# Graph attention in two layers: the exponential's offset as a negated reduce, the last normalisation on ScalarE, and a new order on every engine

### What does this kernel compute?

```python
# layer 0: 6 heads of 64
q, k, v = heads(x @ Wq + bq), heads(x @ Wk + bk), heads(x @ Wv + bv)
probs = softmax(q @ k.T / 8 + where(adj, 0, -9e15))
x = layernorm(x + concat(probs @ v) @ Wf + bf)
# layer 1: 12 heads of 32
h = einsum('bnd,ade->bane', x, W); th = tanh(h)
attn = leaky(th @ w_src + (th @ w_dst).T, 0.2)
attn = softmax(where(adj, attn, -999))
f = elu(concat(attn @ h + b))
gate = sigmoid(x @ H_w.T + H_b)
x = layernorm(x + gate * f + (1 - gate) * x)
```

### What was edited?

Three things. The offset was `z_max * -1 + log(16384)` by a `tensor_scalar`; now `z_max` has a second column that is filled once with -log(16384), and a `tensor_reduce` adds the two columns and negates the sum. The last normalisation was (y2 - mean) * rstd by a `tensor_scalar` of VectorE over 384 columns; now VectorE computes -mean * rstd for each row (`shift_norm1`, one column), and ScalarE computes rstd * y2 + shift over 384 columns. The step lists of all five engines are in a new order, with new PSUM banks. Among others, the maxima and the offset of graph 1 move from the end of a turn to the head of the next, and `z_copy` and `z_exponent` of ScalarE move to the end of the turn; the lists of VectorE and ScalarE are given in full below, with GpSimd's; those of TensorE and SyncE are left out.

```diff
@@ -132,10 +132,10 @@
 
 
 
-GEN_USERS = ("v0", "qk2", "qk1", "h0", "pr0", "ctx1", "h1", "qk0", "ct1", "v1", "f0", "pr1", "pt00", "pt01", "sdt", "g0", "f1", "ctx0", "g1", "ct0", "pt10", "pt11")
-ZP_USERS = ("z1", "sc0", "sc1", "z0")
-LATE_USERS = {"f0": 1, "h1": 1, "g0": 1, "f1": 1, "sdt": 1, "z0": 1, "ctx1": 1, "pr0": 1, "ct1": 1, "z1": 2, "g1": 1, "pr1": 1, "h0": 1}
-BANKS = {"h1": 3, "qk0": 2, "f1": 3, "sdt": 3, "pt00": 1, "pt01": 2, "ctx0": 2, "pt10": 4, "pt11": 1, "ct0": 2, "pr0": 1, "ct1": 4, "g1": 3, "pr1": 4, "qk1": 3, "qk2": 4, "v1": 1, "h0": 2}
+GEN_USERS = ("qk1", "qk2", "h0", "ctx1", "qk0", "h1", "pr0", "v0", "ct1", "v1", "f0", "sdt", "pr1", "pt00", "pt01", "g0", "f1", "ctx0", "pt10", "g1", "pt11", "ct0")
+ZP_USERS = ("sc0", "sc1", "z0", "z1")
+LATE_USERS = {"f0": 1, "h1": 1, "g0": 1, "f1": 1, "sdt": 1, "z0": 1, "ctx1": 1, "pr0": 1, "ct1": 1, "z1": 1, "g1": 1, "pr1": 1, "h0": 1}
+BANKS = {"f0": 4, "h1": 2, "g0": 3, "qk0": 1, "f1": 2, "sdt": 1, "pt00": 1, "pt01": 4, "ctx0": 1, "pt10": 2, "pt11": 4, "ct0": 1, "ctx1": 2, "v0": 3, "pr0": 4, "ct1": 2, "pr1": 2, "qk1": 3, "h0": 4}
 
 
 def bank_of(user):
@@ -235,7 +235,7 @@
 
         dst_row = sb("dst_row", [128, 2, H1, N], BF16)
         z = sb("z", [128, 2, H1 * N])
-        z_max = sb("z_max", [128, 2, H1])
+        z_max = sb("z_max", [128, 2, H1, 2])
         z_off = sb("z_off", [128, 2, H1])
         p1_hi = sb("p1_hi", [128, 2, H1 * N], F16)
         p1_lo = sb("p1_lo", [128, 2, H1 * N], F16)
@@ -249,6 +249,7 @@
         stats2 = sb("stats2", [128, 2, 6])
         moments2 = sb("moments2", [128, 2, 2])
         rstd2 = sb("rstd2", [128, 2, 1])
+        shift1 = sb("shift1", [128, 2, 1])
         out_tile = sb("out_tile", [128, 2, D])
 
         gen = [ctx.enter_context(nc.psum_tensor(f"gen{i}", [128, 512], F32)) for i in range(5)]
...
@@ -849,6 +851,13 @@
                     act.activation(f_neg[:, g, :], f_neg[:, g, :], ACT.Exp, bias=elu_top[:, :], scale=1 / X1_SCALE)\
                         .then_inc(f_exp[g].sem, 1)
 
+                def norm1(g):
+                    act.wait_ge(norm1_shift[g].sem, now(norm1_shift[g]))
+
+                    act.wait_ge(stored[g].sem, prev(stored[g]))
+                    act.activation(out_tile[:, g, :], y2[:, g, :], ACT.Identity, bias=shift1[:, g, :],
+                                   scale=rstd2[:, g, :]).then_inc(out_ready[g].sem, 1)
+
                 def next_x_high():
                     act.wait_ge(xt_loaded.sem, now(xt_loaded))
                     for j in range(C):
@@ -859,46 +868,48 @@
                     act.activation(xt_hi[:, :, :].rearrange("p c n -> p (c n)"),
                                    xt_raw[:, :, :].rearrange("p c n -> p (c n)"), ACT.Copy).then_inc(xt_hi_made.sem, 2)
 
-                turn.step(0, value_part1, 0)
-                turn.later(1, gate_tanh, 1)
-                turn.later(1, z_copy, 1)
-                turn.later(1, z_exponent, 0)
+                turn.late(1, hidden_tanh, 0)
+                turn.later(1, weights1_high, 0)
                 turn.step(0, queries_keys, 1)
-                turn.later(1, weights1_high, 0)
-                turn.late(1, hidden_tanh, 0)
                 turn.step(0, queries_keys, 2)
-                turn.later(1, z_exponent, 1)
-                turn.late(1, hidden_tanh, 1)
                 turn.step(0, queries_keys, 0)
                 turn.step(0, later_weight, "Wf")
+                turn.late(1, hidden_tanh, 1)
+                turn.later(1, z_exponent, 1)
+                turn.later(1, weights1_high, 1)
                 turn.late(0, context_high, 1)
-                turn.later(1, weights1_high, 1)
-                turn.later(1, gate_quarter, 0)
-                turn.step(0, value_part1, 1)
-                turn.step(0, value_part2, 0)
+                turn.step(0, value_part1, 0)
                 turn.step(-1, next_x_high)
-                turn.late(1, hidden_part1, 0)
+                turn.late(1, source_target_copy)
                 turn.step(0, scores_exp, 0)
                 turn.step(0, heads_spread, 0)
                 turn.step(0, heads_spread, 1)
                 turn.late(2, elu_exp, 0)
+                turn.step(0, value_part2, 0)
+                turn.step(0, value_part1, 1)
                 turn.step(0, weights0_high, 0, 0)
-                turn.late(1, source_target_copy)
+                turn.later(1, gate_quarter, 0)
                 turn.step(0, weights0_high, 0, 1)
-                turn.step(0, value_part2, 1)
                 turn.later(1, gate_quarter, 1)
-                turn.late(1, gate_tanh, 0)
+                turn.late(1, hidden_part1, 0)
                 turn.step(0, scores_exp, 1)
                 turn.step(0, later_weight, "W1")
                 turn.step(0, later_weight, "Hw")
+                turn.late(1, hidden_part1, 1)
                 turn.late(2, elu_exp, 1)
                 turn.late(1, z_copy, 0)
+                turn.late(1, gate_tanh, 0)
                 turn.step(1, first_high, 0)
+                turn.step(0, value_part2, 1)
                 turn.step(0, weights0_high, 1, 0)
+                turn.step(0, weights0_high, 1, 1)
+                turn.late(1, gate_tanh, 1)
                 turn.step(1, first_high, 1)
-                turn.late(1, hidden_part1, 1)
                 turn.step(0, context_high, 0)
-                turn.step(0, weights0_high, 1, 1)
+                turn.late(1, z_copy, 1)
+                turn.late(1, z_exponent, 0)
+                turn.late(2, norm1, 0)
+                turn.late(2, norm1, 1)
 
             turns(act, passed, body, first_weights)
 
@@ -918,6 +929,7 @@
             dve.memset(ones_bf[:, :], 1.0)
             dve.memset(dst_row[:, :, :, :], 0.0)
             dve.memset(elu_top[:, :], math.log(X1_SCALE))
+            dve.memset(z_max[:, :, :, 1], -math.log(PSCALE))
             dve.memset(half_neg[:, :], -0.5).then_inc(fills_ready.sem, 1)
             def weight_low(n):
                 dve.wait_ge(w_hi_ready[n].sem, 1)
@@ -1181,13 +1193,13 @@
                     dve.wait_ge(z_leaky[g].sem, now(z_leaky[g]))
 
                     dve.wait_ge(z_offset[g].sem, prev(z_offset[g]))
-                    dve.tensor_reduce(z_max[:, g, :], z[:, g, :].rearrange("p (a n) -> p a n", a=H1),
+                    dve.tensor_reduce(z_max[:, g, :, 0], z[:, g, :].rearrange("p (a n) -> p a n", a=H1),
                                       AX.X, ALU.max).then_inc(z_maxed[g].sem, 1)
 
                 def z_offsets(g):
                     dve.wait_ge(z_maxed[g].sem, now(z_maxed[g]))
                     dve.wait_ge(z_exp[g].sem, prev(z_exp[g]))
-                    dve.tensor_scalar(z_off[:, g, :], z_max[:, g, :], -1.0, math.log(PSCALE), ALU.mult, ALU.add)\
+                    dve.tensor_reduce(z_off[:, g, :], z_max[:, g, :, :], AX.X, ALU.add, negate=True)\
                         .then_inc(z_offset[g].sem, 1)
 
                 def features_inverse(g):
@@ -1233,77 +1245,77 @@
                     dve.tensor_scalar(rstd2[:, :, :], moments2[:, :, 1:2], EPS / 4 * X1_SCALE ** 2, None, ALU.add)\
                         .then_inc(y2_var.sem, 2)
 
-                def norm1(g):
+                def shift_norm1(g):
                     dve.wait_ge(y2_rstd.sem, now(y2_rstd))
 
-                    dve.wait_ge(stored[g].sem, prev(stored[g]))
-                    dve.tensor_scalar(out_tile[:, g, :], y2[:, g, :], moments2[:, g, 0:1], rstd2[:, g, :], ALU.subtract,
-                                      ALU.mult).then_inc(out_ready[g].sem, 1)
-
-                turn.step(0, value_residue, 0)
+                    dve.wait_ge(out_ready[g].sem, prev(out_ready[g]))
+                    dve.tensor_scalar(shift1[:, g, :], moments2[:, g, 0:1], rstd2[:, g, :], -1.0, ALU.mult, ALU.mult)\
+                        .then_inc(norm1_shift[g].sem, 1)
+
+                turn.later(1, z_maxima, 1)
+                turn.late(0, context_inverse, 1)
                 turn.later(1, z_offsets, 1)
+                turn.late(0, context_norm, 1)
+                turn.late(1, hidden_raised, 0)
                 turn.step(0, queries_keys, 1)
                 turn.step(0, weight_top, "W1")
                 turn.step(0, weight_top, "Hw")
-                turn.late(0, context_inverse, 1)
-                turn.late(1, hidden_raised, 0)
                 turn.step(0, queries_keys, 2)
-                turn.late(0, context_norm, 1)
+                turn.step(0, queries_keys, 0)
+                turn.step(0, later_weight, "Wf")
+                turn.late(1, source_target_sums, 0)
+                turn.late(1, hidden_raised, 1)
                 turn.late(0, add_residual, 0)
                 turn.late(0, stats0, 0)
-                turn.late(1, source_target_sums, 0)
-                turn.step(0, queries_keys, 0)
-                turn.step(0, later_weight, "Wf")
-                turn.late(0, moments0, 0)
-                turn.late(0, context_low, 1)
                 turn.late(1, source_target_sums, 1)
```

(101 more changed lines are left out.)

### What did one profiled run look like?

The page is one execution under the profiler, slowest core; times in us unless marked ns, Lnnn a source line. Parts: engine busy times, 40 slices in busy tenths (PEclk is TensorE's granted clock), DMA queues, the critical chain, the costliest instruction groups (busy, mean ns, idle before and its releaser), DMA issues. The chain is left out here.

```text
span 1192.4 us, 32807 instructions
## 1 busy us (share of the span) xinstructions
PE 1025.3 (86%) x10538; PEld 843.8 (71%) x10570; DVE 1046.7 (88%) x1968; ACT 950.7 (80%) x2251; POOL 792.9 (66%) x653
## 2 busy tenths in 40 slices
PE   4689999999999999999999999999999999997650
PEld 4677877777778777777787777777777777775420
DVE  4658998998998999999998998999998998998753
ACT  3448988888888888888898888888988888888564
POOL 2024776677776776777777776777776777776664
PEclk9789999999999999999999999999999999999875
DMA  5022454554544455544344554454445454444343
GB/s 190 14 53 68 118 126 118 126 129 107 127 113 110 125 129 123 132 114 129 99 116 118 136 125 121 113 129 106 118 125 129 119 134 106 122 116 104 91 114 87
DMA packets 315187, 136.50 MB, mean 114 GB/s; under 512 B 268944, under 2 KB 310160, under 8 KB 315152
## 3 DMA queue, kind: packets, MB, share of 16 engines
q1 hardware_dynamic: 315152, 136.06, 45.5%
HBM read 30.56 MB, written 12.58 MB: 36 GB/s over the span
## 5 line engine op out<-in xcount | busy, mean ns | idle before, releaser
L837 ACT ACTIVATE z<-z,z_off 128x128 f32<-128x128 f32 x768 | 231.3, 390 | 63.6 <-DVE z_off L1190 63.5
L1393 POOL TENSOR_TENSOR p_lo<-z,p_hi 128x1536 f16<-128x1536 f32 x64 | 199.5, 3117 | 98.3 <-ACT p_hi L845 98.3
L500 PE MATMUL gen<-W_hi,x1t 128*128 128x384 f16 x384 | 118.3, 366 | 81.9 <-DVE k_lo L982 65.0
L1349 POOL TENSOR_TENSOR prod<-th,w_sd_rows 128x768 f32<-128x768 f32 x64 | 117.0, 1829 | 87.5 <-ACT th L758 87.5
L1398 POOL TENSOR_TENSOR f<-f,x_kept 128x384 f32<-128x384 f32 x64 | 69.5, 1086 | 108.8 <-DVE f L1216 108.8
L810 ACT ACTIVATE p<-p,p_off 128x128 f32<-128x128 f32 x384 | 118.9, 389 | 16.3 <-DVE p_off L1113 16.2
L500 PEld LDWEIGHTS gen<-W_hi,x1t 128*128 128x128 f16 x384 | 40.8, 106 | 119.9 <-DVE k_lo L982 68.4
L1177 DVE SCALAR_TENSOR_TENSOR z<-zp,z 128x1536 f32<-128x1536 f32 x64 | 111.7, 1746 | 3.4 <-ACT z L819 2.0
L1184 DVE TENSOR_REDUCE z_max<-z 128x12 f32<-128x1536 f32 x64 | 111.5, 1742 | 0.4 <-issue 0.3
L500 PE MATMUL gen<-Hw_hi,x1t 128*128 128x384 f16 x384 | 105.2, 329 | 0.0
L979 DVE SCALAR_TENSOR_TENSOR q_lo<-gen,bq_col,q_hi 128x256 fp32r<-128x256 f32 x96 | 45.6, 475 | 63.7 <-ACT k_hi L744 63.7
(11 more groups left out here) (169 smaller groups left out, 4011.1 us busy)
## 6 DMA issues: line engine op xcount, KB each, us to landing
xt_raw<-x_t SPq DMA_DIRECT2D x32, 384.0 KB, 3.9
x_raw<-x SPq DMA_DIRECT2D x32, 384.0 KB, 3.2
x_held<-x SPq DMA_DIRECT2D x64, 192.0 KB, 2.2
x_kept<-x_held SPq DMA_DIRECT2D x64, 192.0 KB, 2.2
out<-out_tile SPq DMA_DIRECT2D x64, 192.0 KB, 1.9
mask_kept<-mask SPq DMA_DIRECT2D x32, 64.0 KB, 1.8
mask<-mask_kept SPq DMA_DIRECT2D x32, 64.0 KB, 1.9
adj<-adj SPq DMA_DIRECT2D x32, 32.0 KB, 2.7
```

The source lines that it names most:

```text
L500: last = pe.matmul(out, a(k), b(k), start=(opens and k == 0 and i == 0), stop=(k == C - 1 and i == 2))
L837: last = act.activation(z[:, g, N * h:N * (h + 1)], z[:, g, N * h:N * (h + 1)], ACT.Exp, bias=z_off[:, g, h:h + 1])
L1349: pool.tensor_tensor(prod[:, g, :].rearrange("p (s d) -> p s d", s=2), th[:, g:g + 1, :].to_broadcast([128, 2, D]), rows["w_sd"][:, :].rea ...
L1393: pool.tensor_tensor(p1_lo[:, g, :], z[:, g, :], p1_hi[:, g, :], ALU.subtract).then_inc(w1_lo[g].sem, 1)
```

### What were the times without the change?

| | |
|---|---|
| median of 3 runs | 1193.16 us (1191.83 to 1194.04) |
| the profiled execution | 1194.23 us, span 1192.4 us |
| TensorE busy | 1025.3 us, 86% |
| VectorE busy | 1046.7 us, 88% |
| ScalarE busy | 950.7 us, 80% |
| GpSimd busy | 792.9 us, 66% |
| mean granted TensorE clock | 0.95 |

### Did it help?

New time over old: 0.957, so faster.

| | before | after |
|---|---|---|
| median, timed together | 1193.60 us (1191.83 to 1195.29) | 1141.70 us (1138.46 to 1147.05) |
| ratio | | 0.957, 95% interval 0.9528 to 0.9611 |
| span of the profiled execution | 1192.4 us | 1138.4 us |
| first variance of layer 0 starts at | 73.38 us | 59.29 us |
| last (32nd) variance starts at | 1124.15 us | 1069.67 us |

The kernel became faster by 52 us, 4.3%. The variance of layer 0 is computed once per turn, so its starts mark the turns. The span fell by 54.0 us: 40.4 us in the 31 turns (31 x 1.30), 14.1 us before the first mark, and 0.5 us was lost again behind the last one (68.3 us before, 68.8 after). Of graph 1's steps at the head of VectorE's new list, the maxima are what moved there from the end of the turn; its offset stood near the head of the old list too.

What follows compares the result with a forecast made beforehand. The prediction took TensorE as the bound at 31.5 us per turn, ScalarE one microsecond below. Saving 1.5 us per turn over 32 turns, 48 us, gave 1145 us, range 1112 to 1178.

Steps and rivals of the forecast that it cites:

- The main cause: VectorE's 12-column offset `tensor_scalar` waits for GpSimd's running `p_lo`, taking 2.84 us; as a reduction about 0.2 us was expected.
- The chain: Late offset delays ScalarE's exponentials and q, k copies, then VectorE, then TensorE; 2.15 us of VectorE's saving lies on it.
- The size per turn: Of TensorE's 2.8 us idle in a 34.3 us turn, 1.5 us comes back, over 32 turns 48 us.
- VectorE's load: VectorE's busy time per turn falls from 32.2 to about 29 us, by the offset's 2.6 and the last normalisation's 0.85.
- ScalarE's load: Two normalisation activations of 384 columns, about 1.0 us, raise ScalarE from 29.5 to 30.5 us per turn.
- The strongest way to the other side: Graph 1's `z_copy`, maxima and exponentials before ScalarE's normalisations grow a 3 us wait per turn: about 1210 us; slower 0.08.

### Why was the prediction right?

The times and mean turns together. The first mark is the start of the first variance of layer 0, which is computed once per turn:

| lists | offset | last normalisation | median us | mean turn us | first mark us |
|---|---|---|---|---|---|
| old | tensor_scalar | VectorE | 1189.9 to 1193.6 | 33.90 | 73.4 |
| old | reduce | VectorE | 1155.9 | 32.72 | 73.3 |
| old, first turn changed | reduce | ScalarE | 1192.7 | 33.90 | 72.0 |
| new | tensor_scalar | VectorE | 1248.9 | 35.89 | 59.1 |
| new | tensor_scalar | ScalarE | 1166.3 | 33.38 | 59.7 |
| new | reduce | VectorE | 1152.3 | 32.95 | 59.4 |
| new | reduce | ScalarE (the change) | 1141.7 | 32.59 | 59.3 |

**The main cause.** The offset of the second softmax, 12 columns, was a `tensor_scalar` of VectorE that waited for a running GpSimd instruction of 3.1 us. Made a reduction, it fell from 2.84 to 0.17 us, and with that alone in the old kernel the time fell from 1190.6 to 1155.9 us, about 35 us. The full change gave 52 us. Cutting GpSimd's instruction in two, with nothing changed on VectorE, brought the same offset to 1.40 us and the time to 1158.0 us, which shows what it was waiting for. In the kernel before, all 36 offsets between 300 and 900 us end 0.03 to 0.04 us behind the GpSimd instruction that they ran beside. By the Trainium skill, page SBUF — State Buffer, section "Who interferes with whom", VectorE in a two-port mode and GpSimd share one pair of ports, which the first to issue holds for its whole instruction; `tensor_scalar` can be in such a mode and `tensor_reduce` on this chip cannot. The traces show no ports, but they agree with what follows: the offset ended with GpSimd's instruction, with the first half when that was cut in two, and as a reduction it took 0.17 us.

**The chain.** The prediction said that the wait ran through ScalarE's exponentials and its copies of q and k to TensorE, which waited 2.35 us per turn for `k_lo`, the low parts of the keys. It did: with the offset alone changed, that wait is gone, and so is ScalarE's wait for the offset of 2.15 us.

**The size per turn.** It counted 1.5 us per turn and 48 us in all. Measured were 1.30 us per turn, 40.4 us in 31 turns, close. Its turn of 34.3 us was 33.90 by the marks, which makes TensorE's 31.5 us 31.2. And the reasoning took TensorE's 31.5 us of busy time per turn for fixed work. It was not: in the kernel before, a turn in which the clock stayed at 1.00 had 30.73 us of TensorE, and one in which it fell to 0.50 behind the idle gap had 32.16 us for the same matmuls. Twelve of 31 turns were of the longer kind, 1.5 us each, and after the change two lost 1.9 us together, so by this estimate some 16 of the 40 us are the clock, which the prediction did not have. In turn, less of the idle time came back than it thought: TensorE's idle time fell from 2.8 us to 2.15 in turns of 33.05 us and to 1.6 in turns of 32.53, where the prediction took back 1.5. The clock is not what the offset alone gained: with only the offset changed it still fell in 17 of the 25 turns from the fifth to the 29th, and the turns without a fall went from 33.5 to 32.3 or 32.4 us.

**VectorE's load.** It was forecast to fall from 32.2 to about 29 us per turn, below TensorE, which was to be the limit with 31.5. It fell from 32.0 to 31.26, and VectorE stayed the busiest engine, ahead of TensorE's 30.9. This step missed. The new order put other `tensor_scalar` beside GpSimd instructions. Timeline of the kernel after, 602 to 605 us:

```profile
...
602.53 1.84 POOL L1379 TENSOR_TENSOR xt_lo<-xt_raw,xt_hi 128x768 fp32r<-128x768 f32 x1
602.74 1.85 DVE L1223 TENSOR_SCALAR f_neg<-f 128x384 f32<-128x384 f32 x1
...
604.62 0.62 ACT L851 ACTIVATE f_neg<-f_neg,elu_top 128x384 f32<-128x384 f32 x1 [0.69 <-DVE f_neg L1223]
...
```

The minimum for the elu went from a mean of 353 to 1118 ns and the first normalisation from 477 to 738 ns: (0.765 + 0.261) x 2 = 2.05 us per turn, which is most of the missing 2.26. The contention was moved, not removed, and it still sets the turn. After the change a steady turn takes 33.05 or 32.53 us: in the longer kind graph 1's first normalisation takes 1.20 us beside a GpSimd instruction, in the shorter 0.47. VectorE is busy 31.26 and 30.73 us in them, apart by the 0.5 us by which the turns are, and TensorE 30.9 in both.

**ScalarE's load.** Forecast to rise by one to 30.5 us per turn, it rose from 29.20 to 30.28. It did not become the limit.

**The start.** The prediction put the whole gain into the turns. 14 us lie before the first mark, in every kernel with the new lists and in none with the old. The traces show where they lie, not what makes them. TensorE stands once behind VectorE's setup of units and biases in both kernels, 5.77 us before and 6.03 after, but it starts the transposes of the first context at 44.59 us before and at 37.43 after, 7.2 us earlier. The second pair's first queries matmul then starts at 51.49 us before, behind its first values and a wait of 1.89 us for the low parts of the softmax weights, and at 37.93 after, with the values behind it. Which of the moved steps and banks does it is open; moving the values and the maximum in the first turn alone gave 1.4 us.

**The strongest way to the other side.** It was that the new order grows a wait of 3 us per turn on ScalarE, ahead of the normalisations, for a time of about 1210 us. No such wait is in the trace: ScalarE waits 0.3 us for them. The sum does not follow either: 32 waits of 3 us are 96 us, which with the 48 us of gain that it counted gives 1241 us and not 1210; and the new lists put the exponentials of graph 0 there, not of graph 1. But the new order has a wait of its own on VectorE's side. With the new order and the old operations the kernel took 1248.9 us, 58 us more than before. In the turn looked at, the last normalisation as two `tensor_scalar` took 3.07 us beside GpSimd's `h_part` and `prod` and held TensorE for 2.91 us. How much of the 58 us that is was not separated. The two operations of the change together took the whole loss away. The parts do not add: in the new lists, undoing the offset costs 25 us, undoing the normalisation's move 11 us, and undoing both 107 us, each uncertain by some 3 us. In the old lists, at the place tried, the move made the turn longer by 1.2 us. The forecast of 48 us came out near the measured 52 in part by luck: the 14 us of the start, which it did not have, stood against 8 us too many in the turns, and in the turns the clock gave what the idle time did not.

### What carries over to other kernels?

- A tiny VectorE instruction that takes microseconds should be laid beside the timeline of GpSimd: if it ends with a GpSimd instruction, change its form (a `tensor_reduce` with `negate` took 0.17 us where a `tensor_scalar` took up to 2.9), or shorten GpSimd's instruction. Both gave about 3% here.
- The same change of one operation gave 11 us in one order and made the turn 1.2 us longer in another. When lists and operations change together, measure the corners: the new lists alone lost 5%.
- A gap of 2.4 us on TensorE cost another 1.5 us through the clock in 12 of 31 turns, so its busy time is not all work that stays.
- After new lists, look again at every `tensor_scalar` for a GpSimd instruction beside it: here one of 384 columns, stretched from 0.47 to 1.20 us, made the turn 0.52 us longer.

### What was not expected of the hardware?

A `tensor_scalar` of one column did not wait. All 64 instances of `shift` in the kernel after (shortest, median, longest in ns):

```profile
...
L1252 DVE TENSOR_SCALAR shift<-moments,rstd x64: 197/203/214, 126.9 to 1134.6; 128x1 f32<-128x1 f32 x64
...
```

All 36 between 300 and 900 us start inside GpSimd's two `h_part` instructions (together 1.74 us, and 0.33 us for the two `shift` in one turn), and none of the 64 took over 0.214 us. With the offset alone changed, the variance, a `tensor_scalar` of two columns, ran beside `v_part`:

```profile
...
L1234 DVE TENSOR_SCALAR rstd<-moments x32: 155/599/630, 141.6 to 1150.1; 128x2 f32<-128x2 f32 x32
...
```

It had a median of 599 ns against 155 at best. So one column was free of the wait and two were not. The Trainium skill, page VectorE: DVE Perf Modes, section "What auto-detection actually checks", ties the two-port mode to sizes that are even or equal in the outermost dimension that is not one; that a single column falls outside is an inference, and fits these two rows. No run here isolates it.

The clock did not fall after every gap. In the kernel before, TensorE had a gap of 2.3 to 2.4 us in each of the 19 turns between 280 and 910 us; in one turn the clock dropped to 0.50 behind it, and in the next (0.69 and 0.93 us busy in two stretches of 2 us) it stayed at 1.00. It fell behind shorter gaps too: with the offset alone changed, TensorE's longest gap between 280 and 910 us was 1.6 us, and the clock fell in 17 of the 25 turns from the fifth to the 29th.
